# A decoder layer on one core: weights split one chunk sooner, constants prepared in early tiles, and another order in the last tiles and in the drain

## The chip, the cores and the metric

The kernel runs on one core of one Trainium2 chip. The metric is the device time of one execution in microseconds (us). A core has a matrix engine (PE; its weight loads are shown apart as PEld), a vector engine (DVE), a scalar engine (ACT), a general engine (POOL) and a queue engine (SP) that issues the transfers. Each engine works through its own list of instructions in order, and the lists meet only at semaphores.

## The reference

Three layers, each with a residual and a layer norm (32 sequences, 256 positions, width 256):

```python
x = _layernorm(x + attn(x, Wq, Wkv, Wo))               # 16 heads of 64
x = _layernorm(x + xattn(x, ctx, w_cq, ..., W_l, b_l))  # context of 77 rows
x = _layernorm(x + ffn(x, Wq, routers, leaf_values, Wout_w, Wout_b))
# xattn: z = concat(c, a, c * a, c * q2c) @ W_l.T + b_l     (a: attention of c over ctx)
# ffn:   gate = sigmoid(x @ Wq.T @ routers.T); leaf_prob = product of the branch
#        probabilities on the path; (leaf_prob @ leaf_values) @ Wout_w.T + Wout_b
```

Attention runs over the 32 sequences (the first axis), for each of the 256 positions.

## The kernel before

**Two blocks.** `attention` (lines 109 to 651) writes the normed rows to DRAM (`y_rows`); `cross_and_tree` (654 to 1145) reads them back and does the other two layers. Each is one `nc.Block` with a list of instructions per engine; the program has every engine meet at the end of a block, before the next one begins.

**Arithmetic.** Products that need accuracy are done in three passes: a tensor is split into a rounded part (`_hi`, a copy on ACT) and the rest (`_lo`, a subtraction on DVE or POOL), and hi*hi, hi*lo and lo*hi are summed in PSUM.

**Attention.** 8192 tokens are 64 tiles T of 128 (4 positions each); 4 tiles are a block of 512 tokens, whose transposed input `x_cols` (one buffer) is loaded by SP (`load_x`), split by ACT (`xhi`) and POOL (`xlo`), and projected to q and k by 16 PE groups (`project_qk(q)`, six matmuls each). The weights come in 8 chunks: ACT splits chunk n (`weights_hi`, line 417), DVE takes the rest (`weights_lo`, 532). Groups q 0 to 3 need chunk 0, 4 to 7 chunk 1, and so on; the values (`project_v`) need chunks 4 and 5. On ACT and DVE chunk n + 1 stands behind the evacuations `qk_out` of chunk n's four groups (lines 423 and 537). Three PSUM banks take turns: banks 0 and 1 are emptied by ACT, bank 2 by DVE.

A tile runs through scores (PE), row maximum and subtraction (DVE, `centre`), exponential (ACT, `exp`), sum and reciprocal (DVE, `inverse_sum`), division (POOL, `divide`), four transposes (DVE, `turn`), context (PE), split of the context (ACT, line 458; DVE, 564), output projection (PE, `project_out`), then residual, statistics and norm (DVE, `norm` and `norm_out`, with the power on POOL, `rstd_of`), and the store (SP). In step T PE's list is (lines 366 to 378):

```python
project_qk(q); project_out(T - 1); project_qk(q + 1); project_v(T + 1, 0)
context(T)
project_v(T + 1, 1); project_qk(q + 2); scores(T + 1); project_qk(q + 3)
```

with the groups of the block after the present one as filling; DVE's list is at lines 551 to 572. The groups run out half way through tile 59. Tiles 60 to 63 have none.

**Constants for the later layers.** At tile 60 SP loads eight weight tensors into buffers that are free by then (lines 228 to 239). After tile 61's division POOL prepares the cross constants (`cross_constants`, 605), ACT and POOL split w2 and w3 (444, 627), and in tile 63 PE multiplies the tree's weights together (`fuse`, 336: 20 matmuls), in front of `context(63)`; ACT (448) and DVE (559, 573) split the two results.

**Cross and tree.** Software pipeline over 32 positions: step t projects t, gates t - 1 and finishes t - 2 and t - 3. At t = 32 and later only the drain is left: PE's list there is `turn_leaves(30)`, `turn_y2(31)`, `gate(31)`, `tree_out(30)` (lines 901 to 916). `y2T_lo` (1066) on DVE stands behind the residual of 29 and `lT_lo` of 30. The last norm of each position is two instructions on POOL (line 1142).

Of the kernel before, what the change touches and what calls it, by code (L numbers as in the profile page):

```python
# [11 lines left out]
P = 128  # L12
# [22 lines left out]
BANKS = 3  # L35
AHEAD = QK + 2 + 2
# [3 lines left out]
def f(ap):  # L40
    return ap.bitcast(F32)
# [67 lines left out]
def attention(nc, sem, xT, x_rows, Wq, Wkv, Wo, small, big, cst, y_rows, y_stored):  # L109
    with ExitStack() as ctx:  # L110
# [34 lines left out]
        raw = {"wl": qT[0][:].rearrange("p (f k) (z e) -> p f k z e", f=4, z=2)[:, :, :, 0, :]}  # L145
        for n, name in enumerate(("fwq", "routers", "leaf_v", "wout")):
            raw[name] = kT[0][:, n * KT:(n + 1) * KT, 0:D]
# [20 lines left out]
        s_pool, w23_hi, fused, fused_hi = sem("pool_setup"), sem("w23_hi"), sem("fused"), sem("fused_hi")  # L168
        POOL_START, LEAF_SD, ROUTERS_PAD = 5, 8, 6
# [15 lines left out]
        with nc.allow_non_contiguous_dma("small vectors"), nc.Block() as block:  # L185
            @block.sync
            def _(sp):
# [16 lines left out]

                load_x(0)
# [15 lines left out]
                for T in range(NT):  # L221
# [4 lines left out]
                    if T % BT == 0 and T // BT + 2 < NBLK:  # L226
                        load_x(T // BT + 2)
                    if T == NT - BT:
                        sp.wait_ge(score_done, NT - BT)
                        for f_ in range(3):  # L230
                            sp.dma_start(raw["wl"][:, f_], WlT[f_ * D:(f_ + 1) * D, :].rearrange("(k p) e -> p k e", p=P))\
                                .then_inc(big_in, 16)
                        sp.dma_start(cst["w4"][:], WlT[3 * D:4 * D, :].rearrange("(k p) e -> p k e", p=P))\
                            .then_inc(big_in, 16)
                        sp.dma_start(raw["fwq"], fWq.rearrange("(k p) e -> p k e", p=P)).then_inc(big_in, 16)
                        sp.dma_start(raw["routers"][:, :, 0:LEAVES - 1], routersT.rearrange("(k p) e -> p k e", p=P))\
                            .then_inc(big_in, 16)
                        sp.dma_start(raw["leaf_v"], leafT.rearrange("(k p) e -> p k e", p=P)).then_inc(big_in, 16)
                        sp.dma_start(raw["wout"], WoutT.rearrange("(k p) e -> p k e", p=P)).then_inc(big_in, 16)
                store_y(NT - 1)  # L240

            NBIG = 16 * 8
            NSMALL = 16 * 9

            @block.tensor
            def _(pe):
# [89 lines left out]
                def fuse():  # L336
                    pe.wait_ge(big_in, NBIG)
                    pe.wait_ge(small_in, NSMALL)
                    pe.wait_ge(s_pool, LEAF_SD)
# [26 lines left out]
                for T in range(NT):  # L366
                    q = QK + 2 + 4 * T
# [4 lines left out]
                    if T == NT - 1:  # L372
                        fuse()
# [5 lines left out]
                project_out(NT - 1)  # L379

# [8 lines left out]
            def _(act):  # L389
# [45 lines left out]
                for q in range(QK, QK + 2):  # L435
                    qk_out(q)
                for T in range(NT):
                    q = QK + 2 + 4 * T
# [5 lines left out]
                    if T == NT - 2:  # L444
                        act.wait_ge(big_in, NBIG)
                        for f_, name in ((1, "w2_hi"), (2, "w3_hi")):
                            act.activation(cst[name][:], raw["wl"][:, f_], ACT.Copy).then_inc(w23_hi, 1)
                    if T == NT - 1:
                        act.wait_ge(fused, 1)
# [740 lines left out]
```

## Time and profile before

| what | value |
|---|---|
| median of 3 runs | 1351.51 us (1350.46 to 1353.82) |
| the profiled execution's own time | 1349.17 us |
| its span, first to last instruction | 1347.4 us |
| PE busy | 1277.7 us, 95% |
| PEld, DVE, ACT, POOL busy | 84%, 70%, 43%, 33% |
| mean granted clock of PE | 0.976 |
| attention, until SP issues the first transfer of the second block | 0 to 940.2 us |

The profiled execution ran 1.8 us longer than its span, and 2.3 us less than the median of the runs. Times in the rows are counted from the span's start. A timeline row gives the start, the duration, the engine, the line and what was written from what; in square brackets is how long the engine had been idle before, and which instruction ended that. Matmuls are pipelined: a row's duration overlaps the next one's, so a row of matmuls is read by its starts.

### The profile page before, as it was taken

The page shows a single profiled execution, that of the slowest core. Times are in us where ns is not written, and L with a number is a line of the kernel's source. Part 1 is how long each engine was busy: PE and PEld are TensorE (multiplying, and loading weights), DVE is VectorE, ACT ScalarE, POOL GpSimd, SP SyncE. Part 2 cuts the span into 40 slices and gives each one's busy share as a digit, 9 for nine tenths or more (in the row PEclk, how much of TensorE's full clock was granted, in tenths as well). Part 3 has the DMA queues.
Part 4 walks back from the last instruction along what each step waited for, and adds up shares of the span by engine and source line. Part 5 has one row for each costly group of instructions (what it writes and reads, how often), then busy time and mean ns, then how long its engine had stood idle before and what let it go on. Part 6 is the DMA issues. An engine that isn't in the chain of part 4 may idle for free. (4 is left out here: it accounts for less than half of the span.)

```text
span 1347.4 us, 44423 instructions
## 1 busy us (share of the span) xinstructions
PE 1277.7 (95%) x19156; PEld 1125.7 (84%) x19156; DVE 938.0 (70%) x2156; ACT 577.7 (43%) x1180; POOL 439.9 (33%) x424
## 2 busy tenths in 40 slices
PE   5899999999999999999999999985799999999995
PEld 4688888888888888888888888864699999999994
DVE  2466666666666666666666666665389999999995
ACT  2322323333232232332322323221588888888871
POOL 1102111111112011111102111113357777777775
PEclk9899999999999999999999999998699999999997
DMA  4001011110110101101011110021112222222211
GB/s 164 17 18 33 26 34 30 30 37 22 35 40 18 42 18 42 34 21 39 19 40 33 26 33 23 21 89 27 51 26 62 63 62 62 63 62 62 63 40 40
DMA packets 57513, 56.16 MB, mean 42 GB/s; under 512 B 9283, under 2 KB 51686, under 8 KB 57318
## 3 DMA queue, kind: packets, MB, share of 16 engines
q1 hardware_dynamic: 57046, 52.80, 13.5%
q8 instruction: 152, 2.49, 0.8%
q10 hardware_dynamic: 272, 0.52, 0.1%
q14 instruction: 43, 0.35, 0.1%
HBM read 36.51 MB, written 16.78 MB: 40 GB/s over the span
## 5 line engine op out<-in xcount | busy, mean ns | idle before, releaser
L602 POOL TENSOR_TENSOR prob<-prob,rowinv 128x512 f32<-128x512 f32 x64 | 67.1, 1049 | 499.1 <-DVE rowinv L499 499.1
L268 PE MATMUL proj_ps<-xT_hi,w_hi 128*128 128x512 f32 x512 | 210.6, 411 | 18.8 <-DVE w_lo L534 18.5
L506 DVE STREAM_TRANSPOSE probT<-prob 32x512 f32<-32x512 f32 x256 | 179.8, 703 | 43.7 <-POOL prob L602 41.1
L268 PE MATMUL proj_ps<-xT_hi,w_lo 128*128 128x512 f32 x512 | 202.4, 395 | 0.0
L268 PE MATMUL proj_ps<-xT_lo,w_hi 128*128 128x512 f32 x512 | 202.1, 395 | 0.0
L332 PE MATMUL o_ps<-wo_hi,vecT_hi 128*128 128x256 f32 x512 | 143.4, 280 | 3.5 <-DVE vecT_lo L564 3.5
L332 PE MATMUL o_ps<-wo_hi,vecT_lo 128*128 128x256 f32 x512 | 143.2, 280 | 0.0
L332 PE MATMUL o_ps<-wo_lo,vecT_hi 128*128 128x256 f32 x512 | 142.9, 279 | 0.0
L415 ACT ACTIVATE prob<-prob 128x512 f32<-128x512 f32 x64 | 40.5, 633 | 215.5 <-DVE prob L490 215.5
L268 PEld LDWEIGHTS proj_ps<-xT_hi,w_hi 128*128 128x128 f32 x512 | 97.5, 190 | 39.8 <-issue 10.8
L485 DVE TENSOR_REDUCE rowmax<-score_ps 128x16 f32<-128x512 f32 x64 | 44.2, 691 | 112.7 <-PE score_ps L301 112.7
L458 ACT ACTIVATE vecT_hi<-vecT_ps 128x1024 fp32r<-128x1024 f32 x64 | 65.7, 1027 | 132.9 <-PE vecT_ps L316 132.9
L268 PEld LDWEIGHTS proj_ps<-xT_hi,w_lo 128*128 128x128 f32 x512 | 97.5, 191 | 22.5
L394 ACT ACTIVATE qT<-proj_ps 128x512 f32<-128x512 f32 x95 | 56.3, 594 | 135.1 <-PE proj_ps L268 133.6
L268 PEld LDWEIGHTS proj_ps<-xT_lo,w_hi 128*128 128x128 f32 x512 | 98.0, 191 | 17.1
L284 PE MATMUL proj_ps<-w_hi,xT_hi 128*128 128x512 f32 x256 | 108.5, 424 | 2.6 <-DVE w_lo L534 2.6
L597 POOL TENSOR_TENSOR rstd<-veps,neg_half 128x1 f32<-128x1 f32 x64 | 35.2, 550 | 231.6 <-DVE veps L521 231.5
L394 ACT ACTIVATE kT<-proj_ps 128x512 f32<-128x512 f32 x96 | 57.0, 593 | 120.1 <-PE proj_ps L268 120.1
L284 PE MATMUL proj_ps<-w_hi,xT_lo 128*128 128x512 f32 x256 | 101.9, 398 | 0.0
L284 PE MATMUL proj_ps<-w_lo,xT_hi 128*128 128x512 f32 x256 | 101.7, 397 | 0.0
L332 PEld LDWEIGHTS o_ps<-wo_hi,vecT_hi 128*128 128x128 f32 x512 | 95.8, 187 | 6.2 <-DVE vecT_lo L564 3.8
L564 DVE TENSOR_TENSOR vecT_lo<-vecT_ps,vecT_hi 128x1024 fp32r<-128x1024 f32 x64 | 78.4, 1225 | 31.9 <-ACT vecT_hi L458 31.9
(161 smaller groups left out, 3350.5 us busy)
## 6 DMA issues: line engine op xcount, KB each, us to landing
x_cols<-in_xT_dram SPq DMA_DIRECT2D x16, 512.0 KB, 3.8
x_res<-in_x_rows_dram SPq DMA_DIRECT2D x64, 128.0 KB, 2.1
y_rows<-y_nat SPq DMA_DIRECT2D x256, 32.0 KB, 1.6
c_nat<-y_rows SPq DMA_DIRECT2D x32, 256.0 KB, 2.7
out_dram<-y SPq DMA_DIRECT2D x64, 128.0 KB, 1.8
cqT<-in_ctxT_dram SPq DMA_DIRECT2D x32, 77.0 KB, 2.4
q_nat<-in_ctx_dram SPq DMA_DIRECT2D x32, 77.0 KB
qT<-in_L_attn_Wkv_dram SPq DMA_DIRECT2D x2, 512.0 KB, 8.7
```

Of the source, the lines that this page charges most:

```text
L268: ins = pe.matmul(dst[:], w[:, j, k, cols], t[:, k, :], start=(m == 0), stop=(m == 5))
L284: ins = pe.matmul(dst[:], t[:, k, toks], w[:, 2, k, cols], start=(m == 0), stop=(m == 5))
L332: ins = pe.matmul(o_ps, t[:, c, :], w[:, c, :], start=(m == 0), stop=(m == 3 * HC - 1))
L394: act.activation(dst, proj_ps[bank_of(n)][:], ACT.Copy).then_inc(evac[bank_of(n)], 1)
L415: act.activation(prob[:], prob[:], ACT.Exp, scale=SCORE_SCALE).then_inc(exp_done, 1)
L458: act.activation(vecT_hi[:].rearrange("q c (p t) -> q p c t", p=2), vecT_ps[:].rearrange("q p (c t) -> q p c t", c=HC), ACT.Copy).then_inc ...
L485: dve.tensor_reduce(rowmax[:].rearrange("p (r n) -> p r n", r=2), s_view, AX.X, ALU.max)\
L506: ins = dve.transpose(probT[b * L:(b + 1) * L, :, (b % 2) * L:(b % 2 + 1) * L], prob[b * L:(b + 1) * L, :, :])
L564: dve.tensor_tensor(vecT_lo[:].rearrange("q c (p t) -> q p c t", p=2), vecT_ps[:].rearrange("q p (c t) -> q p c t", c=HC), f(vecT_hi[:]).r ...
L597: pool.tensor_tensor(rstd[:], veps[:], neg_half[:, 0:1], ALU.pow).then_inc(rstd_done, 1)
L602: pool.tensor_tensor(prob[:], prob[:], rowinv[:].unsqueeze(2).broadcast_to([P, NH, L]), ALU.mult).then_inc(prob_done, 1)
```

## The change

1. The first block's `xT_lo` moves from POOL to DVE; ACT and DVE split chunk n + 1 before they empty the groups of chunk n; chunk 5 is split before `centre(0)` and `exp(0)`.
2. w1 and w4 are loaded at the start; POOL's cross constants follow tile 2's division. w2 and w3 are loaded into `x_cols` at tile 4 and split in tile 5; the leaf values are loaded into `x_cols` at tile 8 and combined in tile 9. The loads of x for blocks 3 and 4 wait for that and go out at tiles 6 and 10 instead of 4 and 8. A copy of w1 and a memset on POOL fall away.
3. In tiles 60 to 63 the lists have another order, shown below.
4. `fuse` and its splits stand behind the last output (the norm of tile 63).
5. In the drain `y2`'s transpose and split come first, and the very last norm (position 31) is done by DVE.

The diff, cut to its core:

```diff
+W23_AT, LEAF_AT = BT, 2 * BT
+TAIL = NT - BT
...
+        raw = {"w2": x_cols[:, :, 0:D], "w3": x_cols[:, :, D:2 * D], "leaf_v": x_cols[:, :, 0:D]}
...
+                sp.dma_start(cst["w1_id"][:], by_rows(WlT[0:D, :])).then_inc(small_in, 16)
+                sp.dma_start(cst["w4"][:], by_rows(WlT[3 * D:4 * D, :])).then_inc(small_in, 16)
...
-                    if T % BT == 0 and T // BT + 2 < NBLK:
+                    if T % BT == 0 and T // BT + 2 < NBLK and T not in (W23_AT, LEAF_AT):
                         load_x(T // BT + 2)
...
+                    if T == W23_AT:
+                        sp.wait_ge(xlo_done, T // BT + 2)
+                        sp.dma_start(raw["w2"], by_rows(WlT[D:2 * D, :])).then_inc(w23_in, 16)
+                        sp.dma_start(raw["w3"], by_rows(WlT[2 * D:3 * D, :])).then_inc(w23_in, 16)
+                    if T == W23_AT + 2:
+                        sp.wait_ge(w23_lo, 2)
+                        load_x(T // BT + 2)
...
             @block.tensor
...
                 for T in range(NT):
+                    if T >= TAIL:
+                        project_v(T + 1, 0)
+                        project_v(T + 1, 1)
+                        scores(T + 1)
+                        project_out(T - 1)
+                        context(T)
+                        continue
...
-                    if T == NT - 1:
-                        fuse()
                     context(T)
...
                 project_out(NT - 1)
+                fuse()
...
             @block.scalar
...
                 xhi(0)
+                weights_hi(0)
                 for n in range(4):
-                    weights_hi(n)
+                    weights_hi(n + 1)
                     for q in range(4 * n, 4 * n + 4):
                         qk_out(q)
-                weights_hi(4)
+                weights_hi(5)
                 exp(0)
-                weights_hi(5)
                 xhi(1)
...
+                    if T >= TAIL:
+                        v_out(T + 1, 0)
+                        v_out(T + 1, 1)
+                        exp(T + 1)
+                        context_hi(T)
+                        continue
...
             @block.vector
...
+                dve.wait_ge(xhi_done, 1)
+                dve.tensor_tensor(xT_lo[0][:], x_cols[:], f(xT_hi[0][:]), ALU.subtract).then_inc(xlo_done, 1)
+                weights_lo(0)
                 for n in range(4):
-                    weights_lo(n)
+                    weights_lo(n + 1)
                     for q in range(4 * n, 4 * n + 4):
                         qk_out(q)
-                weights_lo(4)
+                weights_lo(5)
                 centre(0)
-                weights_lo(5)
                 inverse_sum(0)
...
+                    if T >= TAIL:
+                        turn(T)
+                        centre(T + 1)
+                        v_out(T + 1, 0)
+                        v_out(T + 1, 1)
+                        norm(T - 1)
+                        inverse_sum(T + 1)
+                        norm_out(T - 1)
+                        context_lo(T)
+                        continue
...
+                norm(NT - 1)
+                norm_out(NT - 1)
+                dve.wait_ge(fused_hi, 1)
+                dve.tensor_tensor(cst["gate_lo"][:].rearrange("p k e -> p (k e)"), proj_ps[0][:],
...
             @block.gpsimd
...
-                xlo(0)
...
-                    if T == NT - 3:
+                    if T == 2:
                         cross_constants()
-                    if T == NT - 2:
+                    if T == W23_AT + 1:
                         cross_lows()
+                    if T == LEAF_AT + 1:
+                        leaf_pairs()
...
+                    if t == L:
+                        turn_y2(t - 1)
                     if live(t - 2):
                         turn_leaves(t - 2)
-                    if live(t - 1):
+                    if live(t - 1) and t < L:
                         turn_y2(t - 1)
...
                 for t in STEPS:
+                    if t == L:
+                        round_y2(t - 1)
...
+                    if t == L:
+                        rest_of_y2(t - 1)
...
                         dve.tensor_scalar(veps[1][:], mv[n][:, :, 1], EPS, None, ALU.add).then_inc(r3_var_done, 1)
+                        if b == L - 1:
+                            dve.wait_ge(y_out[b % 2], 16 * CT * (b // 2))
+                            after(dve, r3_rstd_done, b)
+                            for ct in range(CT):
+                                ins = dve.tensor_scalar(y3[b % 2][:, ct, :], r3[b % 2][:, ct, :], mv[n][:, ct, 0:1],
+                                                        rstd[1][:, ct:ct + 1], ALU.subtract, ALU.mult)
+                            ins.then_inc(y3_done, 1)
```

## Rows read from the trace of the kernel before

**Rows 1.** The page's costliest groups: PE's projection of the values' and keys' first matmul.

```profile
L268 PE MATMUL proj_ps<-xT_hi,w_hi 128*128 128x512 f32 x512 | 210.6, 411 | 18.8 <-DVE w_lo L534 18.5
```

**Rows 2.** Stretches: length, busy us (count) of PE, PEld, DVE, ACT, POOL, granted clock, DMA.

```profile
10.80:16.40 5.60, 5.60 (x13) 4.41 (x14) 0.12 (x1) 0.60 (x1) 0.83 (x3) 1.00 1.07 396
16.50:19.20 2.70, 2.70 (x12) 1.99 (x10) 0.47 (x1) 0.60 (x1) 0.00 (x0) 1.00 0.51 89
23.70:26.90 3.20, 3.20 (x9) 2.53 (x8) 0.69 (x1) 0.38 (x1) 0.00 (x0) 0.50 0.00 0
120.00:800.00 680.00, 680.00 (x12491) 573.48 (x12490) 448.44 (x789) 206.22 (x308) 107.66 (x111) 1.00 0.12 32
899.13:911.50 12.37, 8.79 (x229) 7.41 (x228) 8.47 (x16) 3.29 (x5) 1.64 (x3) 1.00 0.40 122
913.64:918.20 4.56, 3.59 (x69) 3.21 (x70) 1.90 (x5) 1.02 (x1) 3.90 (x9) 0.63 0.01 4
1328.00:1334.00 6.00, 5.46 (x24) 5.19 (x24) 2.81 (x14) 0.93 (x2) 3.14 (x3) 0.50 0.07 22
```

**Rows 3.** Timeline of PE: first matmul, first scores, context of tile 0.

```profile
10.79 0.76 PE L268 MATMUL proj_ps<-xT_hi,w_hi 128*128 128x512 f32 x1 [10.79 <-DVE w_lo L534]
...
48.19 1.28 PE L301 MATMUL score_ps<-kT,qT 64*32 64x32 f32 x128 [0.78 <-ACT kT L394]
...
65.07 1.16 PE L316 MATMUL vecT_ps<-probT,v 64*64 64x64 f32 x64
```

**Rows 4.** Timeline of the first 57 us: splits on POOL, DVE and ACT.

```profile
7.21 2.34 POOL L590 TENSOR_TENSOR xT_lo<-x_cols,xT_hi 128x1024 fp32r<-128x1024 f32 x1 [6.78 <-ACT xT_hi L410]
8.11 2.53 DVE L534 TENSOR_TENSOR w_lo<-qT,w_hi 128x1024 fp32r<-128x1024 f32 x1 [6.19 <-ACT w_hi L419]
...
20.87 1.23 DVE L534 TENSOR_TENSOR w_lo<-qT,w_hi 128x1024 fp32r<-128x1024 f32 x1 [3.89 <-ACT w_hi L419]
...
50.16 0.68 DVE L485 TENSOR_REDUCE rowmax<-score_ps 128x16 f32<-128x512 f32 x1
...
53.09 1.04 ACT L410 ACTIVATE xT_hi<-x_cols 128x1024 fp32r<-128x1024 f32 x1
54.28 2.39 POOL L590 TENSOR_TENSOR xT_lo<-x_cols,xT_hi 128x1024 fp32r<-128x1024 f32 x1 [42.49 <-ACT xT_hi L410]
```

**Rows 5.** Timeline in tiles 2 and 3: POOL's division, PE's first group of block 2.

```profile
101.17 1.05 POOL L602 TENSOR_TENSOR prob<-prob,rowinv 128x512 f32<-128x512 f32 x1 [7.88 <-DVE rowinv L499]
...
109.00 0.39 PE L268 MATMUL proj_ps<-xT_hi,w_hi 128*128 128x512 f32 x1
```

**Rows 6.** The page's DMA issues: size and us to landing.

```profile
x_cols<-in_xT_dram SPq DMA_DIRECT2D x16, 512.0 KB, 3.8
```

**Rows 7.** Timeline of DVE: the transposes of tile 60 and of tile 63.

```profile
886.36 2.85 DVE L506 STREAM_TRANSPOSE probT<-prob 32x512 f32<-32x512 f32 x4 [1.16 <-POOL prob L602]
...
925.25 2.85 DVE L506 STREAM_TRANSPOSE probT<-prob 32x512 f32<-32x512 f32 x4 [1.16 <-POOL prob L602]
```

**Rows 8.** Timeline of the end of attention: fused weights, last norm, second block's first transfer.

```profile
924.08 1.89 PE L345 MATMUL proj_ps<-kT 128*128 128x256 f32 x8
...
928.98 0.60 ACT L453 ACTIVATE leafw_hi<-proj_ps 128x512 fp32r<-128x512 f32 x1 [2.38 <-PE proj_ps L351]
...
935.64 0.42 DVE L515 TENSOR_TENSOR res<-o_ps,x_res 128x256 f32<-128x256 f32 x1 [2.66 <-PE o_ps L332]
...
937.67 0.41 DVE L529 TENSOR_SCALAR y_nat<-res,mv,rstd 128x256 f32<-128x256 f32 x1 [0.74 <-POOL rstd L597]
...
940.21 0.82 SPq L760 DMA_DIRECT2D cqT<-in_ctxT_dram  x2
```

**Rows 9.** Timeline of the drain: leaves of position 30, gate of 31, last norm.

```profile
1324.95 0.62 DVE L1029 TENSOR_TENSOR leaf<-th,leaf 128x256 f32<-128x256 f32 x1
...
1328.34 0.55 PE L796 MATMUL gate_ps<-gate_hi,y2T_hi 128*128 128x256 f32 x1 [1.62 <-ACT y2T_hi L944]
...
1342.27 2.42 POOL L1143 TENSOR_SCALAR y<-r,mv,rstd 128x256 f32<-128x256 f32 x2
```

More of the change, by code:

```diff
@@ L463, in _ @@
                     qk_out(q + 3)
+                act.wait_ge(fused, 1)
+                act.activation(cst["gate_hi"][:].rearrange("p k e -> p (k e)"), proj_ps[0][:], ACT.Copy)\
+                    .then_inc(fused_hi, 1)
+                act.wait_ge(fused, 2)
+                act.activation(cst["leafw_hi"][:].rearrange("p k e -> p (k e)"), proj_ps[1][:], ACT.Copy,
+                               scale=2.0 ** -DEPTH).then_inc(fused_hi, 1)
             @block.vector
@@ L575, in _ @@
                                          f(cst["leafw_hi"][:]).rearrange("p k e -> p (k e)"), ALU.mult, ALU.subtract)
-                norm(NT - 1)
-                norm_out(NT - 1)
             @block.gpsimd
@@ L605, in cross_constants @@
                 def cross_constants():
-                    pool.wait_ge(big_in, NBIG)
                     pool.wait_ge(small_in, NSMALL)
-                    chain(pool.memset(raw["routers"][:, :, LEAVES - 1:LEAVES], 0.0))
-                    pairs = raw["leaf_v"].rearrange("p e (m two) -> p e m two", two=2)
-                    chain(pool.tensor_tensor(leaf_sd[:, 0], pairs[:, :, :, 0], pairs[:, :, :, 1], ALU.add))
-                    chain(pool.tensor_tensor(leaf_sd[:, 1], pairs[:, :, :, 1], pairs[:, :, :, 0], ALU.subtract))
-                    chain(pool.tensor_copy(cst["w1_id"][:], raw["wl"][:, 0]))
                     for k in range(KT):
@@ L627, in cross_lows, with leaf_pairs @@
                 def cross_lows():
-                    for f_, name in ((1, "w2"), (2, "w3")):
-                        pool.wait_ge(w23_hi, f_)
-                        chain(pool.tensor_tensor(cst[name + "_lo"][:], raw["wl"][:, f_], f(cst[name + "_hi"][:]),
-                                                 ALU.subtract))
-                xlo(0)
+                    for n, name in enumerate(("w2", "w3")):
+                        pool.wait_ge(w23_hi, n + 1)
+                        pool.tensor_tensor(cst[name + "_lo"][:], raw[name], f(cst[name + "_hi"][:]), ALU.subtract)\
+                            .then_inc(w23_lo, 1)
+                def leaf_pairs():
+                    pool.wait_ge(leaf_in, 16)
+                    pairs = raw["leaf_v"].rearrange("p e (m two) -> p e m two", two=2)
+                    pool.tensor_tensor(leaf_sd[:, 0], pairs[:, :, :, 0], pairs[:, :, :, 1], ALU.add).then_inc(leaf_sd_done, 1)
+                    pool.tensor_tensor(leaf_sd[:, 1], pairs[:, :, :, 1], pairs[:, :, :, 0], ALU.subtract)\
+                        .then_inc(leaf_sd_done, 1)
                 chain(pool.memset(ident[:], 0.0))
@@ L940, in _ @@
                         act.activation(bc_ps, bc_ps, ACT.Exp, bias=neg_m[:], accum_out=ebsum[:]).then_inc(b_exp_done, 1)
-                    if live(t - 1):
-                        after(act, y2Tr_done, t - 1)
-                        after(act, gate_done, t - 2)
-                        act.activation(y2T_hi[:], x_ps[:], ACT.Copy).then_inc(y2T_hi_done, 1)
+                    if live(t - 1) and t < L:
+                        round_y2(t - 1)
                     if live(t + 1):
@@ L1065, in _ @@
                         dve.tensor_scalar(q2[:], q2_raw[:], ebinv[:], None, ALU.mult).then_inc(q2_done, 1)
[L1066 to L1068 removed]
+                    if live(t - 1) and t < L:
+                        rest_of_y2(t - 1)
                     if live(t + 1):
@@ L1180 @@
             a = a[:, _REORDERED[name]]
+        if a.shape == (D, LEAVES - 1):
+            a = _np.concatenate([a, _np.zeros((D, 1), a.dtype)], axis=1)
         if a.ndim == 0:
```

96 lines of the change are left out of this document (49 added, 47 removed).

## The prediction

> **What bounds the kernel now.** I read the stretches first. From 120 to 800 us PE is busy all 680 us at the full clock [rows 2]: work moved about in there is hidden as long as PE doesn't wait, and the change takes no matmul away. What can be had lies where PE waits. There are three such places. The costliest groups show the first: PE waited 18.5 us for `w_lo`, nearly all of its idle time before that line [rows 1]; 10.79 us of that is the wait before the first matmul [rows 3], and the other 7.7 are three waits at the borders of chunks 0 to 3. The second is the tail: one tile from 899.13 to 911.50 took 12.37 us, in which PE was busy 8.79 and DVE 8.47 [rows 2], so neither bounded it; a chain through all engines did. The third is the drain behind the last projection.
>
> **Start.** Before, the context of tile 0 began at 65.07 [rows 3]. After, step by step:
> - x's rest on DVE. The split of x ended as POOL's `xT_lo` began, at about 7.2 [rows 4]. On DVE the same shape takes 1.23 when POOL is quiet (`w_lo` at 20.87, the same subtraction on 1024 columns) against POOL's 2.34: 7.2 + 1.2 = 8.4. Then `weights_lo(0)`, another 1.23: 9.65. PE starts at 9.7 instead of 10.79.
> - Why 1.23 and not 2.53 for that `w_lo`: in the row at 8.11 it lasted 2.53, and ended 1.09 us behind the end of POOL's `xT_lo` (7.21 + 2.34 = 9.55; 8.11 + 2.53 = 10.64) [rows 4]. Now POOL has only its setup by then, which no longer waits for x.
> - The Trainium skill, SBUF — State Buffer, "Who interferes with whom", says that a DVE instruction with two SBUF inputs and a GpSimd instruction that reads SBUF exclude each other. By that rule, the trace agrees: `w_lo` moved only when POOL had ended. The rule also speaks against one place of the change: `weights_lo(6)` and `(7)` now fall on POOL's `xT_lo` of block 1 and on `divide(0)`; by it `turn(0)` comes up to some 2 us later, and the context of tile 0 perhaps 0.5.
> - Chunks 0 to 3. Each next chunk is ready about 2.5 us behind the start of the group before it (a split of 1.0 and a rest of 1.23), and four groups take 5.4, so the three waits go. The first 24 matmuls cost 5.6 + 2.7 = 8.3 as now (13 in 5.60, 0.43 each, then 12 in 2.70, 0.225 each) [rows 2]: 18.0. The other 72 at 0.227: 34.3.
> - The scores still wait 0.78 for the last evacuation and take 1.28 [rows 3]: 36.4. The two value groups (12 matmuls, 2.8, chunks 4 and 5 ready): 39.2.
> - **A new wait takes over.** Group q 16 needs block 1's `xT_lo`, whose split stands behind `exp(0)` on ACT. Now the row maximum starts at 50.16 and `xT_lo` ends at 54.28 + 2.39 = 56.67, 6.5 later, 1.0 of it another split on ACT [rows 4] that has gone ahead. So 5.5 from the maximum, which starts behind `weights_lo(5)` at 37.3: 42.8. PE waits 3.6.
> - Behind it 30 matmuls (q 16 to 19, one value group) at 0.23 are 6.9, and a fall of the clock: after the wait before 22.15 the granted clock was 0.50, its level of 1.2 GHz instead of 2.4, from 23.70 to 26.90 [rows 2], which costs half of 3.2: 1.6. Context of tile 0: 42.8 + 6.9 + 1.6 = 51.3. `turn(0)`, which it needs, ends by 49.5.
> Gain 65.07 - 51.3 = **13.8**. Ends: 11.5 (two more falls of the clock, or DVE late at `turn(0)`) and 15.5 (no fall).
>
> **Early tiles.** POOL's cross constants without the removed copy, memset and leaf pairs took from 913.64 to 918.2, 4.56 us [rows 2]. In tile 2 they start behind the division, 101.17 + 1.05 = 102.2, and end at 106.8; then `xT_lo` of block 2 (2.39) ends at 109.2, where PE wants it at 109.00 [rows 5]: a loss of 0.2 to 0.5. The power of tile 2's norm waits in the same queue and DVE's list behind it slips by some 2.8, less than DVE idles in a tile (448 us busy of 680, so 4.7 of 13.8 idle [rows 2]): I add nothing, up to 2.5 if that cover is gone. The splits of w2 and w3 fill idle time of ACT and POOL: nothing. SP: two more loads at the start, when its queue holds nothing that PE waits for; in tiles 6 and 10 `load_x` stands behind the four stores and the residual's load of that step. It goes out some 12 us ahead of use (a tile takes about 13.8: from 65.07 to 109.00 are three and a piece [rows 3, 5]) and needs 3.8 to land [rows 6], 1.04 and 2.39 to be split [rows 4]: about 4.5 spare. Loss **0.4** (0 to 3).
>
> **Tail.** In the new order `centre(T + 1)` follows `turn(T)` at once, because PE has done the scores of T + 1 early. The exponential then runs under the value's copy and `norm(T - 1)`, the division on POOL under `norm_out` and the context's rest, and `project_out(T - 1)` under `turn(T)`. Nothing is left that DVE waits for, so the tile takes DVE's own work: 8.47 busy [rows 2] and some 0.5 between 15 instructions, 8.95. From `turn(60)` to `turn(63)` it is now 925.25 - 886.36 = 38.89 [rows 7]; after 3 x 8.95 = 26.85: gain 12.0. From the end of `turn(63)` (928.10) to the end of the last y (938.08) are 9.98 [rows 7, 8], less `gate_lo` (0.6, half of a rest on 1024 columns [rows 4]): 9.4. So the last y is 12.6 sooner.
>
> Fused weights: 924.08 to 928.98 is 4.9 on PE [rows 8], then ACT 0.60 and DVE 0.6. They follow `project_out(63)`, which ends 2.4 ahead of the last y (935.64 to 938.08), so they end at -2.4 + 4.9 + 0.1 + 0.6 + 0.1 + 0.6 = 3.9 behind it. Before, SP went on 2.13 behind the y (940.21 - 938.08), of which four stores at 0.41 (the two `cqT` issues took 0.82) leave 0.5 for closing the block [rows 8]: 4.4 now. As a block ends for all engines together, this gives back 2.2. Gain 12.6 - 2.2 = **10.4**. Ends: 7 (a tile of 10 us, or the fused weights at half clock) and 12.6 (nothing given back).
>
> **Drain.** `y2`'s transpose and its rounded part come first; the rest waits only for DVE, whose leaves of 30 end at 1325.57; 0.68 later, 1326.3, plus 0.1: the gate of 31 starts at 1326.4 instead of 1328.34 [rows 9], 1.9 sooner, and all behind it hangs on that. The last norm took POOL 2.42 for two instructions [rows 9]; DVE did the same form and shape in 0.41 (`y_nat`) [rows 8], twice 0.41: 1.6 less. Gain **3.5**. Ends: 2, and 5 if the clock, 0.50 from 1328 to 1334 [rows 2], holds longer because PE's pause is shorter.
>
> **Sum.** 13.8 - 0.4 + 10.4 + 3.5 = 27.3. The profiled execution took 1349.17 (span 1347.4 and 1.8 around it): 1321.9. It lies 2.3 under the median of the runs shown, 1351.51; so I expect a median of **1324**.
>
> **Rivals.**
> - *The start is given back.* The wait for block 1's `xT_lo` is longer, or evacuations behind the earlier splits stall PE (ACT's copy of q 16 still waits for all 8 chunks). For: the new wait of 3.6 is worked out, not seen, and ACT and DVE carry the splits ahead of the copies. Half the start's gain lost: 1331. Chance 0.13.
> - *The tail's chain stays longer than DVE's work.* One link not covered, such as `project_out` behind the context's rest: 11 us a tile, 6.2 more in three tiles: 1330. For: DVE's order has little spare; against: each cover above is longer than what it covers. Chance 0.15.
> - *The fused weights cost nothing.* If SP goes on without the other engines, 2.2 less: 1322. Chance 0.10.
> - *Slower.* The new pause of 3.6 us before q 16 brings the clock down and it stays down in the tiles behind it. A tile's 36 projection matmuls would lose 0.2 each and its 24 output ones 0.1: 9.6 a tile; it decides from four tiles on, since 4 x 9.6 outweighs 27.3 and the bound of 0.3%; six tiles give 1324 + 58 = 1382. Against: the fall at 23.70 was over at 26.90, and from 120 us on the clock held 1.00 for 680 us [rows 2]. Chance 0.02.
> - *The change doesn't do what it says* (the early splits wait for their chunks' loads, the late loads of x stall PE twice, the tail stays): within 0.3%, 1350. Chance 0.03.
>
> **The numbers.** My forecast holds 0.57. A measurement of this kernel can tell about 0.3%, 4 us, from no change. Faster 0.95, same 0.03, slower 0.02. The range takes in both rivals at 1330 and 1331, the better ends on the other side (1.7 at the start, 2.2 at the fused weights, 1.5 in the drain), and the 1 to 2 us by which runs of the kernel before differ from their median: 1318 to 1333.
>
> **What would show it.** Right: the first matmul near 9.7; one wait of 3 to 4 us for POOL's `xT_lo` before q 16, and none for `w_lo` at q 4, 8 and 12; the context of tile 0 near 51; `turn` every 9 us in the tail; DVE's `leafw_lo` the last work before SP's first `cqT`; the gate of 31 some 2 us sooner behind the leaves of 30; the last y3 on DVE, under 1 us. Wrong: waits of PE for an evacuation in the first 35 us; POOL's `xT_lo` named as a releaser of PE in tiles 7 and 11; `turn` with idle time before it in tiles 61 to 63; a clock under 1.00 between 60 and 850.

## The result and the profile after

| | median of 4 runs | lowest to highest | ratio to before, 95% interval |
|---|---|---|---|
| kernel before | 1352.28 us | 1350.46 to 1353.82 | |
| changed kernel | 1322.42 us | 1319.22 to 1323.67 | 0.9777 (0.9760 to 0.9794) |

The changed kernel is faster by 2.2%. The forecast was 1324 (1318 to 1333). The profiled execution took 1322.01, its span is 1320.1 where it was 1347.4: 27.3 us less.

I cut both traces at the same events and set the forecast's terms beside them (gain of the change in us, a loss negative). `turn(T)` and the last y2 (ACT's last write of `y`) count from their starts; the first turn of the second block is PE's first transpose of the rows of y that it has loaded back (`turned_ps`):

| stretch | before | after | gain | forecast |
|---|---|---|---|---|
| first matmul | 10.79 | 9.55 | 1.24 | 1.1 |
| start to the context of tile 0 | 65.07 | 51.53 | 13.54 | 13.8 |
| from there to `turn(60)` | 821.29 | 821.33 | -0.04 | -0.4 |
| `turn(60)` to `turn(63)` | 38.89 | 24.86 | 14.03 | 12.0 |
| `turn(63)` to the end of the last y | 12.83 | 15.43 | -2.60 | 0.6 |
| last y to the first turn of the second block | 6.86 | 8.53 | -1.67 | -2.2 |
| that turn to the last y2 (ACT) | 377.83 | 378.81 | -0.98 | 0 |
| last y2 to the end | 24.63 | 19.61 | 5.02 | 3.5 |
| sum | 1347.4 | 1320.1 | 27.3 | 27.3 |

(The first row is a part of the second.) The sum came out to a tenth, and much of that is luck: the terms from `turn(60)` on were missed by 2.0, -3.2, 0.5, -1.0 and 1.5, and these misses cancel.

**Start.** PE's timeline of the changed kernel, the rows with an idle time and the first context (they answer to [rows 3]):

```profile
9.55 0.76 PE L283 MATMUL proj_ps<-xT_hi,w_hi 128*128 128x512 f32 x1 [9.55 <-DVE w_lo L563]
...
34.94 1.25 PE L316 MATMUL score_ps<-kT,qT 64*32 64x32 f32 x125 [0.78 <-ACT kT L415]
38.57 0.25 PE L316 MATMUL score_ps<-kT,qT 64*32 64x32 f32 x3 [2.39 <-issue]
...
44.52 0.47 PE L283 MATMUL proj_ps<-xT_hi,w_hi 128*128 128x512 f32 x1 [1.16 <-issue]
...
51.53 1.16 PE L331 MATMUL vecT_ps<-probT,v 64*64 64x64 f32 x64
```

The waits for `w_lo` at q 4, 8 and 12 are gone, and the scores start at 34.94 (forecast: 34.3 + 0.8 = 35.1). New is the second scores row: after 125 of 128 matmuls PE stood still for 2.39 us, and the profile names no releaser (`issue`). And the wait before q 16 (44.52) is 1.16, not 3.6. The windows of PE over the same stretch (busy time, count, granted clock, DMA share, GB/s) show where the clock fell, which the forecast had placed behind q 16:

```profile
36.20:38.55 2.35, 0.00 (x0) 1.00 0.00 0
38.60:42.20 3.60, 3.60 (x12) 0.55 0.00 0
42.20:44.00 1.80, 1.15 (x5) 0.95 0.00 0
44.50:51.50 7.00, 6.99 (x30) 1.00 0.28 77
```

**Tail.** DVE's timeline, the turns of tiles 60, 61 and 62 (they answer to [rows 7]; that of tile 63, at 897.72, is shown further below). Only the first has idle time in front, and they are 8.29, 8.28 and 8.29 apart:

```profile
872.86 2.85 DVE L535 STREAM_TRANSPOSE probT<-prob 32x512 f32<-32x512 f32 x4 [1.16 <-POOL prob L645]
...
881.15 2.84 DVE L535 STREAM_TRANSPOSE probT<-prob 32x512 f32<-32x512 f32 x4
...
889.43 2.84 DVE L535 STREAM_TRANSPOSE probT<-prob 32x512 f32<-32x512 f32 x4
```

The last tile in windows of PE: a pause (894.50 to 897.86), the output projection of tile 62, the context and a second pause, then the output projection of tile 63. Both projections ran partly at the clock's lower level, and each needed about 4.4 us, where the one of tile 63 took 3.1 before, at the full clock (second fence, the kernel before):

```profile
894.50:897.86 3.36, 0.01 (x3) 1.00 0.06 15
897.86:902.20 4.34, 4.34 (x24) 0.64 0.19 53
902.20:906.00 3.80, 1.29 (x65) 0.95 0.06 13
906.00:909.20 3.20, 3.19 (x15) 0.50 0.13 31
909.20:910.40 1.20, 1.20 (x11) 0.94 0.00 0
```

```profile
932.40:935.60 3.20, 3.10 (x24) 1.00 0.08 20
```

Behind it, on DVE and on SP's queue, the work that decides when the block closes (answers to [rows 8]):

```profile
912.73 0.42 DVE L558 TENSOR_SCALAR y_nat<-res,mv,rstd 128x256 f32<-128x256 f32 x1 [0.74 <-POOL rstd L640]
913.06 0.69 DVE L616 TENSOR_TENSOR gate_lo<-proj_ps,gate_hi 128x512 fp32r<-128x512 f32 x1
915.97 0.69 DVE L619 SCALAR_TENSOR_TENSOR leafw_lo<-proj_ps,leafw_hi 128x512 fp32r<-128x512 f32 x1 [2.23 <-ACT leafw_hi L491]
```

```profile
904.85 10.02 SPq L206 DMA_DIRECT2D y_rows<-y_nat  x8
916.93 0.83 SPq L805 DMA_DIRECT2D cqT<-in_ctxT_dram  x2
```

SP's last store was issued by 914.87 and its next load went out at 916.93, 0.27 behind `leafw_lo`: SP waited for the other engines.

**Drain.** PE's first of the 12 gate matmuls of the last step, then DVE's last residual and last y3 (they answer to [rows 9]). The gate's matmuls are now 0.12 apart, before 0.21:

```profile
1304.00 0.36 PE L841 MATMUL gate_ps<-gate_hi,y2T_hi 128*128 128x256 f32 x1
```

```profile
1313.56 0.69 DVE L1102 TENSOR_TENSOR r<-out_ps,y 128x512 f32<-128x512 f32 x1 [1.22 <-PE out_ps L841]
...
1316.72 0.74 DVE L1161 TENSOR_SCALAR y<-r,mv,rstd 128x256 f32<-128x256 f32 x2 [0.97 <-POOL rstd L1204]
```

### The profile page after: what moved, and what is told of

Its sections match the earlier page's. It is cut to its first block and busy times, and to the rows that moved or that the text cites. A ratio compares the mean times of both kernels' runs of the same rounds, so it can differ in the third digit from the quotient of the medians.

```text
span 1320.1 us, 44421 instructions
## 1 busy us (share of the span) xinstructions
PE 1270.8 (96%) x19156; PEld 1122.3 (85%) x19156; DVE 938.4 (71%) x2159; ACT 578.0 (44%) x1180; POOL 434.5 (33%) x419
## 3 DMA queue, kind: packets, MB, share of 16 engines
q1 hardware_dynamic: 57046, 52.80, 13.8%
q8 instruction: 152, 2.49, 0.8%
```

## The experiments

Three questions were open: is each part worth what the table says when it stands alone, what stopped PE inside the first scores, and what made the last tile slower. Each run was compared with the kernel before on the same chip (medians of it 1350.6 to 1352.1).

**e1: the start alone, on the kernel before.**

```diff
+ DVE: xT_lo of block 0, weights_lo(0); then weights_lo(n + 1) ahead of the copies of chunk n
+ ACT: weights_hi(0); then weights_hi(n + 1) ahead of the copies of chunk n
- POOL: xlo(0)
```

> The kernel before with the start of the change alone: x's rest of block 0 on DVE, every split one chunk sooner. Theory: the start is a term of its own and shifts all behind it as it is. The context of tile 0 begins near 51.5 instead of 65.07, the turn of tile 63 13.5 us sooner than before (925.25), so near 911.7; total 13.5 less than before, about 1338.5. Rival (the start's gain is partly given back in the tail or behind it): over 2 us less. Second question, the 2.39 us that PE stood still inside the scores of tile 0: if it comes from PE's own program running on without a wait (its instructions are fetched late), it is here too, near the 125th of the 128 matmuls; if it comes from the two loads that the change adds to SP's queue at the start (they are not in this kernel), it is gone, the row maximum starts near 37.4 and the context of tile 0 near 50.1.

Measured: 1339.86 us, ratio 0.991 (0.9892 to 0.9928): 12 less by the medians, 10.8 by the spans of the two traces. Context of tile 0 at 50.76; `turn(63)` at 911.65, 13.6 sooner, as the theory has it. Then, in the old order, 2.6 were lost between that turn and the last y (15.42 instead of 12.83), so in this trace the rival holds too: over 2 us were given back in the tail. All 24 matmuls of the output projection of tile 62 ran at the lower clock (first row). PE's stop was there, at the same place, so SP's added loads are not its cause:

```profile
907.50:912.80 5.30, 5.25 (x24) 0.50 0.16 43
```

```profile
33.67 1.25 PE L301 MATMUL score_ps<-kT,qT 64*32 64x32 f32 x125 [0.78 <-ACT kT L394]
37.42 0.31 PE L301 MATMUL score_ps<-kT,qT 64*32 64x32 f32 x3 [2.50 <-issue]
```

**e2: the old order in the last four tiles.**

```diff
-                    if T >= TAIL:
+                    if T >= NT:
```

(in the lists of PE, ACT and DVE)

> The changed kernel with the old order of all engines in the last four tiles; the fused weights stay behind the last output projection. Theory: the new order is worth 14.0 from the turn of tile 60 to that of tile 63 (38.9 here, 24.9 with it), but PE then has so little to do that its clock falls in the last tile, which cost 3.2; here PE has its old share of work, the clock stays at its upper level in the last output projection (2.9 us for its 24 matmuls instead of 4.4), and the last y ends 9.4 behind the turn of tile 63 instead of 12.6. Total 10.8 more than the changed kernel: near 1333. Rival (the clock falls in the last tile whatever the order, or the 3.2 come from something else): 14 more, near 1336.5.

Measured: 1336.59, ratio 0.9894 (0.9878 to 0.9911): 14.2 more than the changed kernel by the medians (13.1 by the spans), nearer to the rival's figure. `turn(60)` to `turn(63)` took 39.24. The theory's second half fell: the clock came down in the last output projection here too (the last row covers most of its matmuls), and the last y ended 14.24 behind the turn. But PE did not have all of its old work: the fused weights stayed behind the last output, and where they had stood PE now waited 4.38 ahead of the context of tile 63.

```profile
915.09 1.48 PE L331 MATMUL vecT_ps<-probT,v 64*64 64x64 f32 x64 [4.38 <-DVE probT L535]
918.95 0.58 PE L347 MATMUL o_ps<-wo_hi,vecT_hi 128*128 128x256 f32 x1 [2.38 <-DVE vecT_lo L584]
```

```profile
918.90:923.00 4.10, 4.05 (x20) 0.55 0.07 18
```

**e3: x's rest of block 0 back on POOL.**

```diff
- DVE:  xT_lo[0] = x_cols - xT_hi[0]
+ POOL: xlo(0)
```

> The changed kernel with x's rest of block 0 back on POOL; the splits stay one chunk sooner. Theory (POOL's instruction and DVE's subtraction of two SBUF tiles exclude each other): the first w_lo on DVE takes about 2.5 us instead of 1.2 and ends 1.1 us behind POOL's xT_lo; PE starts at 10.7 to 10.8 instead of 9.55, and the scores of tile 0 start 1.2 later. Rival (they run side by side, and only the place of the subtraction mattered): w_lo takes 1.23 and ends at 9.4, PE waits for POOL's xT_lo alone and starts at 9.6 to 9.7: no loss.

Measured: 1321.09 in a single execution. DVE's first two `w_lo` took 3.76 together, with it on DVE 2.35; the second alone is 1.2, so the first took 2.5, and PE started at 10.66: they exclude each other, as the theory has it. The rule of the Trainium skill that the prediction weighed (SBUF — State Buffer, "Who interferes with whom") says so too; the trace agrees. But the scores of tile 0 started at 34.96, not 1.2 later:

```profile
7.98 3.76 DVE L563 TENSOR_TENSOR w_lo<-qT,w_hi 128x1024 fp32r<-128x1024 f32 x2 [6.07 <-ACT w_hi L440]
```

```profile
10.66 0.76 PE L283 MATMUL proj_ps<-xT_hi,w_hi 128*128 128x512 f32 x1 [10.66 <-DVE w_lo L563]
...
34.96 1.25 PE L316 MATMUL score_ps<-kT,qT 64*32 64x32 f32 x125 [0.78 <-ACT kT L415]
```

What gave the 1.1 back is at the start of PE's list: the number of first matmuls that stand 0.43 apart, before they go over to 0.23. It was 13 in the trace of the changed kernel, 8 here, and between 7 and 13 in all 12 traces of this start (7 in e1, which starts at 9.52; 12 in e2), at 0.2 each. In e5 it was 8 as well, with x's rest on DVE: PE started at 9.52 and the scores at 33.89, 1.1 sooner than here. So at an equal count the 1.1 of the start is there in the scores. If the count doesn't hang on when PE starts, the 1.1 is a gain in the mean over many runs; two traces suggest it, they don't settle it. The Trainium skill, TensorE: Matmul & The Clock Gate, Part 1, says that the count of slow first matmuls changes from run to run of one kernel (6, 11 or 14 in its example); the traces agree (7 to 13).

**e4: the old order in the drain, the last y3 still on DVE.**

```diff
-                    if t == L:            # turn_y2, round_y2, rest_of_y2 first
+                    if t == 2 * L:
```

> The changed kernel with the old order in the drain (y2 turned behind the leaves, rounded and split behind the leaves' parts); the last y3 stays on DVE. Theory: of the drain's 4.95 the last norm on DVE keeps 1.6 to 1.7; the gate of the last step starts 1.9 to 2.0 later behind the leaves of 30 than with the new order, and in that pause the clock falls again (12 matmuls in 2.9 instead of 1.6): 3.2 more than the changed kernel. Rival (the clock in the gate has nothing to do with the pause): 1.9 more, and the 12 matmuls take 1.6.

Measured: 1326.00 in a single execution; from the last y2 to the end 23.33, where the changed kernel takes 19.61 and the kernel before 24.63. The gate started 5.56 behind the last y2 (before 5.57, changed 3.51) and its matmuls were 0.21 apart again, so the theory holds in both parts: 2.05 for the order, 1.2 for the clock in the gate. From the 24.63 of before to the 23.33 here are 1.3 for the norm on DVE, and it is worth more: the last 12 matmuls took 2.49 here, from the first to the last start, and 1.81 before.

```profile
1305.00:1307.00 2.00, 0.57 (x2) 0.50 0.35 122
1307.00:1309.00 2.00, 2.00 (x11) 0.50 0.00 0
```

**e5: the fused weights in PE's pauses.**

```diff
 PE, tile 63:
+    fuse_gate()          # proj_ps[0], in front of project_out(62)
     project_out(62); context(63)
+    fuse_leaf()          # proj_ps[1]
     project_out(63)
-    fuse()
 ACT: gate_hi ahead of context_hi(63), leafw_hi behind it
 DVE: gate_lo ahead of norm(62), leafw_lo ahead of norm(63)
```

> The changed kernel with the two fused weights moved into pauses that PE has in the last tile: the gate's half (1.9 us) ahead of the output projection of tile 62, the leaves' half (3.1 us) between the context and the output projection of tile 63; their rounded parts and rests go into pauses of ACT and DVE. Theory (the last tile lost about 3 us because its pauses brought the clock down, and the block closes for all engines together): no fall of the clock there, each output projection takes 2.9, the last y ends near 910.5 instead of 913.15 if the turn of tile 63 is where it was, and SP's first load of the next stage follows the y by 2.1 (its four stores and the closing) instead of 3.8: 4 us less, near 1318. Rivals: the clock falls all the same (2 us less, from the closing alone); or SP did not wait for the other engines (then the y alone counts, at most 2.6 less).

Measured: 1316.80, ratio 0.9745 (0.9721 to 0.9770): 5.6 less than the changed kernel, 4 expected. The clock stayed at 1.00 through the last tile, the y ended 12.89 behind the turn, and SP's first load came 2.12 behind that y (912.17 against 910.05). With both numbers met, this run carries the explanation of the tail: the pauses of 3.35 and 2.52 us were followed by the lower clock, the one of 1.42 that is left was not, and the block closes with its slowest engine. It fills the pauses and moves the fused weights at once; how long a pause may be, it doesn't tell.

```profile
894.00:897.16 3.16, 1.87 (x8) 1.00 0.04 10
897.16:901.40 4.24, 4.11 (x88) 1.00 0.20 54
901.40:905.40 4.00, 4.00 (x28) 1.00 0.14 34
905.40:907.60 2.20, 2.09 (x18) 1.00 0.02 6
```

**e6: block 1's split of x ahead of the exponential of tile 0 on ACT.**

```diff
                 weights_hi(5)
-                exp(0)
                 xhi(1)
+                exp(0)
```

> The changed kernel with block 1's split of x on ACT ahead of the exponential of tile 0. Theory: POOL's xT_lo of block 1 is done near 39.3, the wait of PE before group q 16 (0.3 to 1.3 in four runs of this start) goes, the context of tile 0 starts 1 us sooner (near 50.4), and nothing else changes: 1 us less. Rival: DVE's splits of the last two chunks (two SBUF inputs) and POOL's division now fall together otherwise, the turn of tile 0 comes later than PE has its value group done, and the gain is 0 or below. The pause in the scores of tile 0, near 125 of 128 matmuls, stays at 2.2 to 2.5 under both.

Measured: 1320.57 in a single execution. POOL's `xT_lo` was done at 38.49, the wait before q 16 is gone, a smaller one for ACT's copy took its place three groups later (0.58), and the context of tile 0 started at 49.86, 1.1 to 1.7 sooner than in the traces of the changed kernel. The scores had started sooner too (34.23 against 34.52 and 34.94); from their start to the context it took 15.63, where the changed kernel took 16.45 and 16.59. So the edit is worth 0.8 to 1.0 there, as the theory has it; in the total it is within the scatter.

**e7: the first value group ahead of the scores of tile 0.**

```diff
-                scores(0)
-                for h in range(2):
-                    project_v(0, h)
+                project_v(0, 0)
+                scores(0)
+                project_v(0, 1)
```

> The changed kernel with the first value group (12 matmuls) ahead of the scores of tile 0, where PE now waits 0.78 for the last evacuation. Question: what stops PE for 2.2 to 2.5 us inside these scores. Theory (PE's own instructions: those that were there at the start are used up at a fixed place of its program): the stop comes 12 matmuls sooner within the scores, after 113 of them or near it, again 2 to 2.5 us long. Rival 1 (the stop belongs to the scores themselves, their operands or their bank): it stays after 125. Rival 2 (it hangs on the time, on what else is under way near 36 us): it stays at 36.2 us, so inside or ahead of the scores at another count. Total: the 0.78 is filled, the row maximum comes 0.6 later; within 1 us of the changed kernel.

Measured: 1323.71 in a single execution. The stop came after 118 matmuls:

```profile
34.65 1.21 PE L316 MATMUL score_ps<-kT,qT 64*32 64x32 f32 x118
37.86 0.27 PE L316 MATMUL score_ps<-kT,qT 64*32 64x32 f32 x10 [2.00 <-issue]
```

None of the three figures was hit. It isn't the scores' own (it moved), nor a moment of time: it began at 34.92 in e1, 35.14 in e5 and 36.19 in the changed kernel, each after exactly 125. It belongs to a place in PE's list, but the 12 matmuls put ahead of it moved it by 7 and not by 12, which I can't explain from the profile. The wait before q 16 grew to 4.11, so the order gains nothing.

**e8: SP loads the context rows of step 0 first.**

```diff
+                wait for the stores of y; load_c(0)
                 load_qT(0); load_qT(1); load_q(0); load_q(1)
-                wait for the stores of y; load_c(0)
                 load_c(1)
```

> The changed kernel with SP's loads at the start of the second stage in another order: the context rows of step 0 first, the four loads of the queries behind them. Theory (the first turn of the second stage waits for these rows, which SP issues behind four loads of 0.41 each): the first turn comes 1.6 sooner behind SP's first issue, 3.1 to 3.2 instead of 4.75; its scores need the tilted queries only 3 us later, so the gain stays: 1.6 less in total. Rival (the rows wait for the stores of the last y to land, or the transfers share the same engines): 0.3 or less.

Measured: 1319.27 in a single execution. The first turn of the second block came 2.80 behind SP's first load instead of 4.75, a little more than expected. The span doesn't show it cleanly: the last tile was 1.5 shorter than in the changed kernel's trace, and the drain 1.4 longer (20.99 against 19.61; the gate's last matmuls are 0.21 apart again).

**e9 and e10: the three together, and the last stores on two queues.** e9 is e5, e6, and `load_c(0)` behind `load_qT(0)` and `(1)`. e10 is e5, e6, e8, and:

```diff
 SP:  store_y(63): 2 of the 4 stores
+ACT: the other 2, behind leafw_hi
```

> The changed kernel with the fused weights in PE's pauses (as in e5), block 1's split of x ahead of the exponential (as in e6), and in SP's queue the context rows of step 0 behind the first two loads of queries instead of behind four. Theory: the three do not touch each other. The context of tile 0 near 50, the last y 12.9 behind the start of the turn of tile 63, SP's first load 2.1 behind that y, and the first turn of the second stage 5.8 behind it instead of 6.6 (the stores of the last y land about 1.6 behind their issue, so these rows cannot go out before 3.0): 1.8 less than e5, near 1315. Rival (the pauses that the earlier start leaves bring the clock down in the last tile again, or the gains hide behind one another): e5's time or more, 1317 and up.

> As e9, but half of the last y's four stores go out on ACT's queue and the context rows of step 0 are SP's first load of the second stage. Theory: SP needs 0.83 for its two stores instead of 1.70, so the block closes near 1.3 behind the last y, the stores land near 2.4, and the first turn of the second stage starts 5.0 to 5.2 behind the last y: 0.6 to 0.8 less than e9, near 1314. Rival (the closing of the block or the landing of ACT's stores takes as much longer): e9's time.

Measured: e9 1316.28, ratio 0.9739 (0.9720 to 0.9759); e10 1314.80, ratio 0.9729 (0.9710 to 0.9749). In both traces the last tile was as in e5 (12.88 and 12.87). The first turn of the second block came 5.87 behind the last y in e9, as expected, and 4.88 in e10 (5.0 to 5.2 expected). Against e5 the gain of e9 is within the scatter (0.5 in the median, 1.5 in the span); e10 is the fastest of all here, and its interval lies below that of the changed kernel in e11 (0.9753 to 0.9801), which was compared with the same runs of the kernel before.

**e11 and e12: both kernels once more, unaltered.**

> The changed kernel once more, unaltered. Theory: what was read from single traces as fixed comes again (the first matmul near 9.5, the stop of PE after 125 of 128 score matmuls, the turn every 8.3 from tile 60 to 63, 3.8 from the last y to SP's first load of the second stage), and what hangs on where the clock falls does not: from the start of the turn of tile 63 to the end of the last y between 14.0 and 16.5 (15.43 in the first trace), from the last y2 to the end of the program 19.6 to 21. Rival (the 15.43 belongs to this program as such): 15.4 within 0.2 again.

> The kernel before once more, unaltered, for its last tile: 12.83 from the start of the turn of tile 63 to the end of the last y in the trace on which the prediction stood, with no fall of the clock in the last output projection. Theory (where the clock falls in the pauses of the tail changes from run to run, and 12.83 was the luckiest place): between 12.8 and 15.5, with a granted clock under 1.00 in another stretch of the last 30 us than 913 to 918. Rival (the program sets it, and the old order is free of it): 12.8 within 0.2, and the fall again in the context and scores near 12 to 7 us ahead of that turn.

Measured: e11 1320.89, ratio 0.9777 (0.9753 to 0.9801); e12 1354.90 in a single execution. The changed kernel: first matmul 9.67, stop after 125 (2.20), turns 8.29 apart, last tile 16.54 where it had been 15.43, so the program as such doesn't set it. SP's first load came 4.13 behind the last y, where 3.8 had been expected as fixed. All of the last output projection ran at the lower clock this time (second row):

```profile
897.30:902.00 4.70, 4.69 (x32) 0.64 0.17 49
905.68:910.90 5.22, 5.22 (x24) 0.50 0.08 19
```

The kernel before: last tile 13.96 where it had been 12.83, and this time PE's stop was in it too:

```profile
47.69 1.25 PE L301 MATMUL score_ps<-kT,qT 64*32 64x32 f32 x125 [0.78 <-ACT kT L394]
50.97 0.31 PE L301 MATMUL score_ps<-kT,qT 64*32 64x32 f32 x3 [2.04 <-issue]
```

So 12.83 was the best of two, and it was the one the forecast stood on. The stretches of all traces side by side show which are fixed and which are not:

| trace | context of tile 0 | `turn(60)` to `turn(63)` | `turn(63)` to last y | y to first turn | last y2 to end |
|---|---|---|---|---|---|
| before, twice | 65.07, 66.21 | 38.89, 41.47 | 12.83, 13.96 | 6.86, 6.68 | 24.63, 25.28 |
| e1 | 50.76 | 39.60 | 15.42 | 6.56 | 24.66 |
| e2 | 51.40 | 39.24 | 14.24 | 8.38 | 19.60 |
| changed, twice | 51.53, 50.97 | 24.86, 24.88 | 15.43, 16.54 | 8.53, 9.01 | 19.61, 20.26 |
| e3 | 51.81 | 24.86 | 14.01 | 8.31 | 20.52 |
| e4 | 51.29 | 24.87 | 16.52 | 8.84 | 23.33 |
| e6 | 49.86 | 24.87 | 15.45 | 8.89 | 19.63 |
| e7 | 52.41 | 24.88 | 16.41 | 8.29 | 19.59 |
| e8 | 51.39 | 24.87 | 13.97 | 6.66 | 20.99 |
| e5, e9, e10 | 50.97, 50.32, 50.71 | 24.87, 24.86, 24.86 | 12.89, 12.88, 12.87 | 6.59, 5.87, 4.88 | 19.69, 19.95, 19.68 |

The new order's three tiles agree to 0.02 in ten traces; the old order's differ by 2.6 in four. The last tile differs by 2.6 among the seven traces that have the new order without e5's edit, and by 0.02 among the three with it.

## Why the prediction was right

**Start: right in size, by another road.** First matmul 9.55 (9.7), no wait at q 4, 8 and 12, scores at 34.94 (35.1), context at 51.53 (51.3). But the step "PE waits 3.6" and "a fall of the clock" behind q 16 did not happen in that form. PE stopped for 2.39 inside the scores, the value groups behind this stop ran at the lower clock from 38.6 to 42.2, and the wait before q 16 was only what was left, 1.16. Block 1's split hung on the row maximum, as the forecast said, and from there to the end of `xT_lo` it took 44.42 - 38.86 = 5.56 (5.5). But the maximum started 1.6 late because of the stop, and so q 16 did, at 44.52 (42.8); it was made up because the clock was back at 1.00 by then, and the 1.6 put down for its fall behind q 16 wasn't used. That the end agreed to 0.2 is partly chance. The exclusion of DVE's subtractions and POOL was as the forecast had it: 2.5 against 1.2 in e3, and 4.11 for the two `wo_lo` of e7 that fell on POOL's `xT_lo` and division, against 2.36 where they met neither. On the late splits it cost 0.3 here (2.67), not the 2 that were allowed for.

**Early tiles: right, 0.04 where 0.4 was put.** POOL's cross constants took 88.63 to 93.23, `xT_lo` of block 2 ended at 95.69, and PE waited 0.19 at 95.79. From 100 to 850 PE was busy all 750 us at the full clock, so neither the late loads of x nor the splits of w2 and w3 cost anything:

```profile
100.00:850.00 750.00, 750.00 (x13648) 1.00 0.12 32
```

**Tail: the mechanism right, two terms mis-sized.** "8.47 busy and some 0.5 between 15 instructions, 8.95" was the step that was too high: taken together, nothing lies between DVE's instructions there. Three neighbours of its timeline in the changed kernel:

```profile
896.32 0.35 DVE L558 TENSOR_SCALAR y_nat<-res,mv,rstd 128x256 f32<-128x256 f32 x1
896.59 1.22 DVE L584 TENSOR_TENSOR vecT_lo<-vecT_ps,vecT_hi 128x1024 fp32r<-128x1024 f32 x1
897.72 2.84 DVE L535 STREAM_TRANSPOSE probT<-prob 32x512 f32<-32x512 f32 x4
```

The first ends at 896.67 and the next starts at 896.59; that one ends at 897.81 and the turn starts at 897.72. Other neighbours are up to 0.05 apart. In sum the durations of a tile's 15 instructions are 8.57, and the tile takes 8.29. That gave 2.0 more than forecast. The step "from the end of `turn(63)` to the end of the last y are 9.98, less `gate_lo`: 9.4" failed the other way: 12.6. It took over the clock of the one trace of before, in which PE's pause of 2.40 ahead of the last projection was not followed by a fall, and it took off 0.6 for `gate_lo`.

That the loss is the clock's is shown by what the last tile consists of. Take the two output projections in it (tiles 62 and 63, 24 matmuls each, from the first to the last start) out of its length, and in all ten traces of the new order 6.97 to 7.17 are left. The two projections took 5.71 to 5.73 together in e5, e9 and e10 and 6.99 to 9.42 in the seven others, 8.30 in the changed kernel. So of its 15.43 about 2.5 belong to the clock, and with the clock up the chain takes 12.88, 0.6 more than the forecast's 9.4 (12.25 from the turn's start). The 0.6 is what the forecast had taken off for `gate_lo`; taking it out of the chain was worth 0.1 to 0.2 only (7.20 are left in the same way in the first trace of before).

What brings the clock down is shown less fully. In the seven traces without e5's edit PE paused 3.1 to 3.4 ahead of the projection of tile 62, and the clock fell in it each time; ahead of that of tile 63 it paused 2.5 to 2.65, and the clock fell in five of the seven (not in e3 and e8). In the old order a pause of 2.4 stood ahead of the last projection, and the clock fell in it in e2 and e12, not in e1 and the first trace of before. In e5, e9 and e10, with one pause of 1.42 left, it didn't fall at all. So filling the pauses, together with moving the fused weights, keeps the clock up; a pause of about 2.5 may be followed by a fall or not, and that differs from run to run.

**Fused weights: right.** SP went on 3.78 behind the last y (forecast 4.4) and the rival that they cost nothing fell: 1.67 were given back (2.2 forecast), and e5, which takes them from behind the last output, gains 1.9 there (6.59 against 8.53).

**Drain: right, at the upper end of its range.** The gate came 2.06 sooner behind the last y2 (1.9), the last norm took 1.68 less (1.6: from the power's start to the last y3 1.56 where it was 3.24), and the gate's 12 matmuls ran at the full clock and took 1.5 instead of 2.7, the case that the forecast had named as its upper end. That the clock goes with the order is no single draw: in all four traces with the old drain (the two of before, e1 and e4) the 12 matmuls are 0.21 apart, and of the ten with the new one nine have them 0.12 apart, e8 only the first few.

**Cross stretch.** The 0.98 lost there is scatter: from the first turn to the last y2 the 14 traces lie between 377.8 and 379.3, the two kernels among each other.

**Left open.** What stops PE after 125 score matmuls was not settled. It came in 13 of 14 traces (at 118 in e7), 2.0 to 2.5 us long. A packet of the instruction queue was moved shortly ahead of it, in the changed kernel between 35.75 and 36.00, where the stop begins at 36.19, and PE went on about 2.7 behind that packet; the first trace of before had its packet at 41.0, ahead of the scores, and no stop. That speaks for PE's own instructions coming late. Against it: the changed kernel has another such packet between 45.50 and 45.75, and PE did not stop there. No run took the packet away, so it is argued, not shown.

## What to carry to other kernels

In a stretch that is bound by one engine's instructions, go by the distance of their starts, not by their durations plus a gap. Then ask what pauses the matrix engine is left with: a pause may be covered by another engine's work and still cost time, because the matmuls behind it may run at half clock (here 1.3 to 3.7 us in the last tile). Useful work put into the pauses, here the fused weights, can keep the clock up. A block that closes for all engines is as late as its last one, so work that nobody waits for in the block doesn't belong behind its last output. And a stretch of a single trace in which the clock fell or didn't is one draw: take a second trace before it becomes a term.

## What the runs showed of the hardware

- PE's stop inside the scores of tile 0, at a fixed place of its list, 2.0 to 2.5 us, in both kernels. Behind it, the next 9 matmuls of the changed kernel ran at the lower clock (7 in e4).
- In the 12 traces with the new start the first 7 to 13 matmuls of the program are 0.43 apart although the profile's clock column reads 1.00 there (the changed kernel from 9.5 to 14.9):

```profile
9.50:14.90 5.40, 5.35 (x13) 1.00 1.05 397
14.90:34.10 19.20, 19.20 (x85) 1.00 0.24 71
```

- A good part of the gap between the two blocks is the time until SP gets to the load of the rows that the first turn needs. In e5, with four stores and four loads ahead of it on SP's queue, that load went out 3.87 behind the last y and the turn came 2.72 later (6.59); in e10, with the last four stores on two queues and this load first, it went out 2.19 behind the y and the turn came 2.69 later (4.88).
- The last tile without its two output projections takes 6.97 to 7.17 in ten traces; the 48 matmuls of these projections take 5.7 with the clock up and up to 9.4 with it partly down.
